# A subtraction of a quarter moves from GpSimd to ScalarE in a two-engine reciprocal chain

## The edit

The instruction that adds -0.25 leaves GpSimd's step RL and becomes a second activation in ScalarE's step SQ, with the function Identity and a bias column that VectorE fills once at the start. It signals the same semaphore as before, on which GpSimd's multiplication waits. No other step moves in any engine's order.

```diff
+        minus_quarter = small[:, 15:16]
...
                 elif kind == "SQ":
                     act.wait_ge(resid_made, m.at(2, n + 1))
                     act.activation(resid, resid, ACT.Square, bias=three_half, scale=-1.0).then_inc(resid_squared, 1)
+                    act.wait_ge(resid_squared, m.at(2, n + 1))
+                    act.activation(resid, resid, ACT.Identity, bias=minus_quarter).then_inc(resid_series, 1)
...
                 elif kind == "RL":
-                    pool.wait_ge(resid_squared, m.at(2, n + 1))
-                    nc.gpsimd.tensor_scalar(resid, resid, -0.25, None, ALU.add).then_inc(resid_series, 1)
                     pool.wait_ge(resid_series, m.at(2, n + 1))
                     both = [128, 2, HALFW]
                     nc.gpsimd.tensor_tensor(rs[:, n, :].rearrange("p (c t) -> p c t", c=2),
...
+            v.memset(minus_quarter, -0.25)
```

## What the kernel has to compute

```python
qkv = jnp.einsum('bshx,bhxz->bshz', q_cos, kv_cos) + jnp.einsum('bshx,bhxz->bshz', q_sin, kv_sin)
denom = 1.0 / (jnp.einsum('bshd,bhd->bsh', q_cos, k_cos.sum(axis=1))
               + jnp.einsum('bshd,bhd->bsh', q_sin, k_sin.sum(axis=1)) + 1e-05)
o = qkv * denom[..., None]
```

## The kernel as it stood

| What | Value |
|---|---|
| median of three runs | 2362.27 us |
| profiled execution, its own time | 2370.66 us |
| its span | 2368.9 us |
| PE (TensorE matmul) busy | 2199.1 us, 93% |
| DVE (VectorE) busy | 1943.0 us, 82% |
| ACT (ScalarE) busy | 1612.5 us, 68% |
| POOL (GpSimd) busy | 1654.6 us, 70% |
| chain that ended last | PE 61%, POOL 16%, DVE 6%, DMA 5%, ACT 5%, issue 4% |
| stretch 1000.00 to 1068.20 us | PE busy 66.11, DVE 59.14, ACT 50.27, POOL 51.18 |

### One profiled run, no edit

How to read it: one execution, slowest core, us unless ns; L and a number is a source line. 1 busy time by engine, 2 the same in 40 slices (tenths; PEclk the granted TensorE clock), 3 DMA queues, 4 the chain that set the end, 5 groups by cost and what they waited for, 6 DMA issues and landing times.

```text
span 2368.9 us, 44809 instructions
## 1 busy us (share of the span) xinstructions
PE 2199.1 (93%) x15620; PEld 1101.4 (46%) x15620; DVE 1943.0 (82%) x2631; ACT 1612.5 (68%) x3077; POOL 1654.6 (70%) x1809
## 2 busy tenths in 40 slices
PE   5379999999999999999999999999999999999972
PEld 5224444444544444444444444444444444444441
DVE  6257888988888889888888888888888988888853
ACT  0167777777777777777777777777777777777730
POOL 0314577777877787778777777787777777877786
PEclk7589999999999999999999999999999999999985
DMA  9633332333343333234433233334432334333111
GB/s 237 130 51 45 66 62 54 48 56 73 73 73 73 64 59 49 48 72 73 73 70 61 52 49 59 73 73 73 71 61 53 52 55 73 73 66 62 29 28 34
DMA packets 485709, 156.62 MB, mean 66 GB/s; under 512 B 438688, under 2 KB 472336, under 8 KB 485360
## 3 DMA queue, kind: packets, MB, share of 16 engines
q1 hardware_dynamic: 485488, 153.75, 34.8%
HBM read 95.41 MB, written 51.38 MB: 62 GB/s over the span
## 4 chain that ended last, share of the span: by engine, by line
PE 61%; POOL 16%; DVE 6%; DMA 5%; ACT 5%; issue 4%; SPq 2%; POOLq 0%; ACTq 0%; DVEq 0%
PE ps L607 14%; PE ps L659 9%; PE ps L650 7%; PE ps L596 6%; PE ps L624 4%; PE ps L633 4%; POOL prod L915 3%; ACT ebuf L737 2%; PE ps L672 2%; DVE kbuf L1051 2%; PE ps L579 2%; PE ps L670 2%; PE ps L684 2%; PE ps L574 2%; PE ps L678 2%
## 5 line engine op out<-in xcount | busy, mean ns | idle before, releaser
L742 ACT ACTIVATE ebuf<-ps,small 128x896 f32<-128x896 f32 x448 | 450.6, 1006 | 251.7 <-PE ps L624 223.8
L1057 DVE SCALAR_TENSOR_TENSOR qbuf<-ps,ebuf 128x896 f32<-128x896 f32 x448 | 487.0, 1087 | 100.8 <-ACT ebuf L742 98.0
L1051 DVE SCALAR_TENSOR_TENSOR kbuf<-ps,ebuf 128x1024 f32<-128x1024 f32 (+1 forms) x416 | 490.4, 1179 | 93.6 <-ACT ebuf L737 75.8
L871 POOL TENSOR_TENSOR qbuf<-spread_r,qbuf 128x896 f32<-128x896 f32 x224 | 469.2, 2095 | 65.6 <-ACT spread_r L786 63.2
L737 ACT ACTIVATE ebuf<-ps,small 128x1024 f32<-128x1024 f32 (+1 forms) x416 | 449.4, 1080 | 86.8 <-PE ps L596 68.5
L607 PE MATMUL ps<-kbuf,xcs 128*64 128x512 f32 (+1 forms) x1600 | 440.7, 620 | 5.8 <-DVE kbuf L1051 3.6
L659 PE MATMUL ps<-qbuf,gmat 128*64 128x224 f32 x3584 | 389.5, 359 | 4.2 <-DVE pbuf L1077 2.7
L659 PEld LDWEIGHTS ps<-qbuf,gmat 128*64 128x64 f32 x3584 | 238.3, 137 | 158.5 <-issue 74.5
L1133 DVE TENSOR_TENSOR prod<-ps,gate 112x1024 f32<-112x1024 f32 x224 | 272.7, 1218 | 26.0 <-POOL ffn L921 15.7
L915 POOL TENSOR_TENSOR prod<-prod 112x512 f32<-112x512 f32 x224 | 285.2, 1273 | 3.4 <-DVE prod L1133 3.4
L1071 DVE TENSOR_TENSOR qbuf<-ps,qbuf 128x896 f32<-128x896 f32 x224 | 243.3, 1086 | 35.9 <-PE ps L650 32.6
(11 more groups left out here) (141 smaller groups left out, 3200.3 us busy)
## 6 DMA issues: line engine op xcount, KB each, us to landing
z<-zd SPq DMA_DIRECT2D x256, 196.0 KB, 3.9
zd<-zhl SPq DMA_DIRECT2D x64, 392.0 KB, 4.1
qbuf<-in_x SPq DMA_DIRECT2D x16, 784.0 KB, 9.3
xt<-in_x SPq DMA_DIRECT2D x256, 49.0 KB
xd<-xn SPq DMA_DIRECT2D x128, 98.0 KB, 2.9
out<-ffn SPq DMA_DIRECT2D x256, 49.0 KB
xkt<-xd SPq DMA_DIRECT2D x32, 384.0 KB, 6.3
shifted<-nat SPq DMA_DIRECT2D x128, 52.6 KB, 5.1
```

The costliest lines, as they stand in the source:

```text
L742: act.activation(ebuf[:, 1, 0:2 * G * PT].rearrange("p (a b) -> p a b", a=2), o[:, :, 0:G * PT], ACT.Exp, bias=minus_one).then_inc(qexp_ma ...
L871: nc.gpsimd.tensor_tensor(qbuf[:, 2:4, n, :], spread_r[:, :, :], qbuf[:, 2:4, n, :], ALU.mult)\
L1051: v.scalar_tensor_tensor(kbuf[0:w, m.at(KS, n) % 2, 0:DH * c].rearrange("p (a b) -> p a b", a=c), o[0:w, 0:c, :], 1.0, ebuf[0:w, 0, 0:DH * ...
L1057: v.scalar_tensor_tensor(qbuf[:, k0:k0 + 2, j, :], o[:, :, 0:G * PT], 1.0, ebuf[:, 1, 0:2 * G * PT].rearrange("p (a b) -> p a b", a=2), AL ...
```

## Expected

TensorE was taken as the bound, busy 66.1 of 68.2 us a turn. A gain of 5 to 6 us in the first half and a cost of 3 us in the second summed to about -2 us: 2360 us, range 2344 to 2377 us.

## On the chip

About level: a run takes 0.34% less time than it did.

With the change the kernel takes 2354.95 us (median of 19 runs, 2346.10 to 2367.23) against 2362.27 us before (median of 19). The ratio is 0.9966 with a 95% interval of 0.9951 to 0.9981: a gain of 0.34%, which is 8.0 us (4.5 to 11.6 us); the medians themselves are 7.3 us apart. The forecast of 2360 us, with a range of 2344 to 2377 us, holds it.

The account below looks back on a forecast made before the run.

Parts of the forecast that it names:

- The forecast's term of 5 to 6 us: First half: the copy of the high half starts some 0.17 us sooner; 0.2 us an image, 5 to 6 us over 32 images.
- the term for the second half: Second half: half a microsecond more in ScalarE's queue delays evictions and ring slots; some 0.1 us reaches TensorE, 3 us in all.
- strongest way to the other side: Second half's delay reaches TensorE whole, 0.48 us an image, nothing won in the first half: 15 us, so 2377 us.
- the forecast's sum: Whole kernel: first half's gain and second half's cost together give about -2 us, far under half a per cent.
- The rival that the time freed on GpSimd pays: GpSimd's queue: 49 us leave it; dismissed because both engines have over 15 us of slack a turn; no chance given.

## Afterwards

### Why the prediction was right in its range and its sign, and where it missed

**The cause of the outcome.** An undisturbed turn of the pipeline, in which each step is done for one image, fell from 66.61 to 66.48 us, and 32 times 0.13 us are 4.2 of the measured 8.0 us. This half of the gain has its cause shown; the other half is only narrowed down below. The turn fell because TensorE waits once an image for ScalarE's copy of the high half, and that copy now starts 2.36 us after the square of the first half instead of 2.49 us. With the change in the first half alone the turn was 66.48 us too; in the second half alone it stayed at 66.61 us; with GpSimd's queue filled up again by a spare addition it was 66.47 us. So the shorter serial chain of the first half (ScalarE's square, the subtraction, GpSimd's multiplication, ScalarE's copy) gives it, and not the 48 us that left GpSimd.

**Where the expected gain went.** The forecast said that the multiplication would start about 0.3 us sooner, but that ScalarE's own steps, pushed back by the second activation, would leave the copy only 0.17 us. Both held: 0.34 us and 0.13 us. Before, the copy followed 0.04 us behind GpSimd's multiplication; now GpSimd ends 0.25 us before the copy, and ScalarE's queue sets it. Two kernels show this queue to be the limit. With the subtraction left out and an idle activation behind the square, the multiplication ended 0.51 us sooner than with the change and the turn was 66.33 us, only 0.15 us less. With the idle activation away as well it was 65.97 us. The forecast's term of 5 to 6 us measures 4.2 us by the turn and 4.9 us by TensorE's wait for the copy in all (25.9 to 21.0 us); it had rounded its 0.17 us up to 0.2.

The Trainium skill, in "ScalarE: Activation LUTs", section "What ACT_TABLE_LOAD costs", says that back-to-back activations overlap by about 93 ns. The trace agrees where the second needs nothing of the first: it started 0.39 us after one that took 0.48 us. Where it waits for the first one's result, as in this change, it started after 0.51 us, 0.03 us behind the first one's end, and the overlap is lost.

**The step that failed** is the term for the second half. The forecast had the half microsecond in ScalarE's queue there reach TensorE as 0.1 us an image, 3 us in all, and as its strongest way to the other side 0.48 us an image, 15 us. With the change in the second half alone the undisturbed turn is 66.61 us, as before: nothing of it arrives. What this run did show is a gain of 0.33% (0.14 to 0.53%) that no term of the forecast had. So the forecast's sum, 2 us faster, lies outside the measured 4.5 to 11.6 us: the sign came from the first half's term, but that the time stayed inside the range owes as much to the width of the range.

**The turns that aren't undisturbed.** The forecast took 68.2 us for a turn and didn't ask why it was longer than the 66.61 us of an undisturbed one. In the kernel before, TensorE waits 0.2 to 0.7 us for a transfer ahead of the logits' 28 small matmuls in 8 of 24 turns; in 7 of these its granted clock then falls to the lower level (1.2 GHz), and the turn takes 2.1 to 2.5 us more. The table counts the turns with such a wait and those with a fall of the clock in one profile of each kernel. The excess is what the 24 turns took beyond 24 undisturbed ones of the same kernel, in us. The last two columns are the mean granted clock of all runs of the kernel, and of the kernel before beside them.

| Kernel | ratio | waits | falls | excess | clock | before |
|---|---|---|---|---|---|---|
| before | | 8 | 8 | 26.2 | | |
| bias column alone | 0.9997 | 8 | 7 | 27.3 | 0.9583 | 0.9580 |
| change in the first half alone | 0.9957 | 8 | 6 | 23.7 | 0.9588 | 0.9583 |
| subtraction left out, second half | 1.0013 | 7 | 5 | 23.3 | 0.9575 | 0.9591 |
| subtraction left out, both halves | 0.9889 | 10 | 3 | 23.4 | 0.9592 | 0.9583 |
| the change | 0.9966 | 0 | 0 | 6.0 | | |
| the change, GpSimd refilled | 0.9940 | 6 | 4 | 22.3 | 0.9592 | 0.9583 |
| change in the second half alone | 0.9967 | 6 | 1 | 13.0 | 0.9607 | 0.9583 |
| the same, GpSimd refilled | 0.9964 | 4 | 4 | 18.6 | 0.9617 | 0.9591 |
| idle activation in the second half | 0.9981 | 3 | 1 | 12.2 | 0.9617 | 0.9600 |
| left out, idle activation in both halves | 0.9940 | 5 | 1 | 9.5 | 0.9603 | 0.9580 |

The first five kernels give ScalarE no additional activation in the second half, and the other six do. The excess is 23 to 27 us in the five and 6 to 22 us in the six, and the granted clock is higher than beside it by 0.0017 to 0.0025 in four of the six and by no more than 0.0010 in any of the five. Each of these differences has an uncertainty of about 0.002, so only their agreement tells. For the change in the second half alone the 0.0024 of 2370 us are an estimated 5.7 us of full clock, of the 7.8 us gained. The counts are of one execution each: the change was profiled in one of its fastest runs, which flatters it, and the change with GpSimd refilled, the weak member of the six, in its slowest.

The ratios narrow the cause down. With the second half alone and GpSimd's queue refilled the ratio was 0.9964, so it isn't GpSimd's load. With the second half's subtraction simply left out it was 1.0013, so it isn't the shorter chain. With an idle activation of ScalarE alone in that half, which shortens nothing, it was 0.9981 (0.9965 to 0.9998). So the later queue of ScalarE gives some gain of its own, if a small one.

**What stays open.** It isn't shown that this is the other half of the measured 8.0 us. The idle activation's 4.5 us (0.5 to 8 us) would fill the gap beside the turn's 4.2 us, but the halves don't add up in this way: the first half alone, without anything in the second, gained about 10 us (4 to 17 us), and the subtraction left out in both halves gained some 6 us beyond its turn as well. The intervals are too wide to say whether the first half, too, gains beyond its turn. Nor is it settled why a ScalarE queue that runs later in the second half leaves fewer disturbed turns. The margin there is small: in two undisturbed turns of the kernel before, the last of the four loads that the logits need landed 0.3 us ahead of them, so a few tenths of a microsecond decide between a wait and none. The second store of the normalized tokens, which doesn't feed these loads but is issued while the last of them is under way, moves: from 41.48 us after the start of an undisturbed turn to 41.56 us with the change and to 41.69 us with the second half alone or the idle activation. That was not tried by itself.

The rival that the time freed on GpSimd pays was weighed and set aside by the forecast ("the totals count for nothing"), and that held: with GpSimd's queue filled up again the undisturbed turn kept its 66.48 us to 0.01 us, and the ratio was 0.9940 with the whole change and 0.9964 with its second half alone.

### What to carry to other kernels

When a step moves from one engine to another inside a chain that alternates between them, look at the whole queue of the engine that takes it: the chain's next step there starts at the later of its input and its place in the queue, and the second may have been only some tenths of a microsecond from binding. Measure such a change by the shortest turn of a pipelined kernel, where 0.13 us is plain in one profile; the median of whole runs, spread over 20 us here, needs many rounds and also contains events that the step doesn't make. A load that doesn't bind can still move the time a little, here by 0.19%, so a small gain of a whole run is no proof of the mechanism that one had in mind.

### What was unexpected of the hardware

A wait of TensorE of only 0.2 to 0.7 us ahead of 28 matmuls of 8 columns was in 7 of 8 turns of the kernel before followed by a granted clock at the lower level (1.2 GHz) and a turn about 2 us longer, though TensorE had been busy right up to the wait. The wait isn't enough by itself: over the profiles of all eleven kernels 35 of 65 turns with such a wait had a fall, and the kernel before had one fall in a turn without one. The Trainium skill, in "TensorE: Matmul & The Clock Gate", section "HAM oscillation — how this bites in real kernels", tells of matmuls that run slow again behind a wait for a DMA, in an example with waits of some 3 to 5 us. This trace agrees in kind alone: the wait shown was 0.23 us.

By the profile, GpSimd took 0.77 us to add a constant to 128x224 float32 numbers and 0.61 us to multiply two tensors of that shape, so the operation with one input was the slower. The Trainium skill, in "GPSIMD Engine Reference", section "4.1 Engine selection", has one-input operations at about line rate and two-input ones about 2 times slower than VectorE's. That compares the engines and not GpSimd's own two forms; the measurement decides here: 0.77 us with one input against 0.61 us with two, where ScalarE did the same subtraction in 0.48 us.
